# Weights split in place in three group buffers, scores in fp32, and the probabilities scaled by ScalarE

## What was changed

The two 16-bit parts of a weight now lie inside its own fp32 word: the word's upper two bytes, read as bf16, are the high part, and the difference is written as fp16 over the lower two. So the weights land by DMA straight in the group buffers, of which there are three instead of two; the staging ring and ScalarE's copies for the high parts are gone. Matmuls and VectorE read and write these parts with a stride of four bytes. The output projection's pieces land in 12 slots: nine in the group buffers as each of the last groups is used up, three in working space. The score matmuls take the query and key tiles in fp32 instead of three fp16 products, so VectorE's two subtractions for their low parts are gone. The scaling of the probabilities by the reciprocal row sum moves from one VectorE multiply to four ScalarE copies with a scale, ahead of the copies of the transposes. In VectorE's list the reciprocal of the row sums ("sp", with the weight piece hung on it) now stands before the query decay ("qd").

```diff
+def halves(words):
+    high = words.bitcast(BF16).rearrange("p (n two) -> p two n", two=2)[:, 1, :]
+    low = words.bitcast(F16).rearrange("p (n two) -> p two n", two=2)[:, 0, :]
+    return high, low
...
-    def high(act, k):
-        staged, dst, _ = parts(k)
-        act.wait_ge(w_in[k % STAGE], 16 * (k // STAGE + 1))
-        if PIECES[k][0] == "w":
-            positive(act, m.q_done, (PIECES[k][1] - 1) * TILES)
-        nc.scalar.activation(dst[0], staged, ACT.Copy).then_inc(w_high, 1)
...
     def low(dve, k):
-        staged, dst, _ = parts(k)
-        dve.wait_ge(w_high, k + 1)
-        nc.vector.tensor_tensor(dst[1], staged, dst[0], ALU.subtract).then_inc(w_ready, 1)
+        words, _, landed, turn = home(k)
+        high, low = halves(words)
+        dve.wait_ge(landed, 16 * turn)
+        nc.vector.tensor_tensor(low, words, high, ALU.subtract).then_inc(w_ready, 1)
...
     def load(eng, k):
...
+        if piece[0] == "w":
+            positive(eng, m.q_done, (piece[1] - 2) * TILES)
+        else:
+            eng.wait_ge(m.x_split, 2 * TILES)
...
-                wv = [m.Wg[g % 2][i][:, c, cols] for i in range(2)]
+                wv = [m.Wg[g % 3][i][:, c, cols] for i in range(2)]
...
-                    for i, (x, y) in enumerate(((0, 0), (0, 1), (1, 0))):
-                        mm(SC[:, 2 * hp + b, :], rows(x), KRT[:, y, own(b)], start=False, stop=(i == 2), skip_group_check=True)
+                    mm(SC[:, 2 * hp + b, :], QT[:, b, 2 * hp:2 * hp + 2, :].rearrange("p h t -> p (h t)"), KRT[:, own(b)],
+                       start=False, stop=True, skip_group_check=True)
...
+        def prob(n, p):
+            act.wait_ge(srs_ready, n + 1)
+            act.wait_ge(sexp_done, n + 1)
+            positive(act, pt_done, n - 1)
+            for j in range(4):
+                last = a(PR[:, p, j, :], Es[:, p, j, :], ACT.Copy, scale=srs[:, p, j:j + 1])
+            last.then_inc(p_ready, 1)
...
-        run([("qe", 1), ("se", 2), ("kvc", None), ("kg", None), ("o", 3), ("tc", 1), ("ke", None), ("d", None)],
-            [("qe", 1), ("se", 2), ("o", 3), ("tc", 1)],
+        run([("qe", 1), ("se", 2), ("kvc", None), ("kg", None), ("o", 3), ("pr", 2), ("tc", 1), ("ke", None), ("d", None)],
+            [("qe", 1), ("se", 2), ("o", 3), ("pr", 2), ("tc", 1)],
...
         def s_prob(n, p):
             dve.wait_ge(sexp_done, n + 1)
+            positive(dve, p_ready, n - 1)
             v.reciprocal(srs[:, p, :], ssum[:, p, :]).then_inc(srs_ready, 1)
-            dve.wait_ge(srs_ready, n + 1)
-            positive(dve, pt_done, n - 1)
-            v.tensor_tensor(PR[:, p], Es[:, p], srs[:, p, :].unsqueeze(2).broadcast_to([P, 4, POS]), ALU.mult).then_inc(p_ready, 1)
...
-        run([("qm", 1), ("ss", 2), ("qr", 1), ("qd", 1), ("sp", 2), ("kr", None), ("ktl", 1), ("qtl", 1), ("pta", 2)],
-            [("qm", 1), ("ss", 2), ("qr", 1), ("kd", None), ("qd", 1), ("sp", 2), ("ktl", 1), ("qtl", 1), ("pta", 2)],
+        run([("qm", 1), ("ss", 2), ("qr", 1), ("sp", 2), ("qd", 1), ("kr", None), ("pta", 2)],
+            [("qm", 1), ("ss", 2), ("qr", 1), ("kd", None), ("sp", 2), ("qd", 1), ("pta", 2)],
```

More of the change, by code:

```diff
@@ L33 @@
 AGW = ER + NE
-PARTS = (F16, BF16)
 SCORE = 1.0 / float(np.sqrt(DH))
@@ L65 @@
 FIRST_POOL = 2
-STAGE = 4
+RING = 3 * PAIRS
 SLOT = 2 * GW
+AUX_SEMS = 4
 WO_N = HEADS // 2
-WO_RING = 6
 WO_LAG = 4
[L73 to L82, removed]
+WO_PER = 3
+WO_THIRDS = [2, 0, 1]
+WO_SLOTS = 12
+WO_LOOP = 8
 WO_AHEAD = 4
@@ L497, in norm_stage, with home @@
                 high=high, low=low)
+def halves(words):
+    high = words.bitcast(BF16).rearrange("p (n two) -> p two n", two=2)[:, 1, :]
+    low = words.bitcast(F16).rearrange("p (n two) -> p two n", two=2)[:, 0, :]
+    return high, low
 def weights_stage(nc, io, m):
     sem = m.sem
[L505 to L509, removed]
+    w_in, aux_in = [sem(f"w_in{i}") for i in range(RING)], [sem(f"aux_in{i}") for i in range(AUX_SEMS)]
+    w_first, w_second, w_ready = sem("w_first"), sem("w_second"), sem("w_ready")
+    aux_turn = {a: i for i, a in enumerate(AUX)}
+    last_of_sem = {a: AUX[i - AUX_SEMS] for i, a in enumerate(AUX) if i >= AUX_SEMS}
+    def home(k):
         piece = PIECES[k]
@@ L513, in parts @@
             _, g, i = piece
[L514 to L518, removed]
+            words = m.Wg_words[g % 3][:, i * SLOT:(i + 1) * SLOT]
+            return words, io["wqkv"][g, :, 2 * i * GW:(2 * i + 2) * GW], w_in[(g * PAIRS + i) % RING], g // 3 + 1
+        turn = aux_turn[piece]
+        if piece[0] == "base":
+            words, src = m.base[:, piece[1] * HID:(piece[1] + 1) * HID], io["base"][piece[1]]
         elif piece == "ag":
-            dst, src = [m.AG[x].rearrange("p k n -> p (k n)") for x in range(2)], io["ag"]
+            words, src = m.AG_words[:], io["ag"]
         else:
-            dst, src = m.LB, io["lb"]
-        return ring[:, k % STAGE, 0:src.shape[-1]], dst, src
+            words, src = m.LB_words[:], io["lb"]
+        return words, src, aux_in[turn % AUX_SEMS], turn // AUX_SEMS + 1
     def split(eng, count):
@@ L531, in load @@
     def load(eng, k):
-        staged, _, src = parts(k)
-        split(eng, k - STAGE + 1)
-        eng.dma_start(staged, src).then_inc(w_in[k % STAGE], 16)
-    def high(act, k):
-        staged, dst, _ = parts(k)
-        act.wait_ge(w_in[k % STAGE], 16 * (k // STAGE + 1))
-        if PIECES[k][0] == "w":
-            positive(act, m.q_done, (PIECES[k][1] - 1) * TILES)
-        nc.scalar.activation(dst[0], staged, ACT.Copy).then_inc(w_high, 1)
+        piece = PIECES[k]
+        words, src, landed, _ = home(k)
@@ L543, in low_pool @@
+        if piece[0] == "w":
+            positive(eng, m.q_done, (piece[1] - 2) * TILES)
+        else:
+            eng.wait_ge(m.x_split, 2 * TILES)
+            if piece in last_of_sem:
+                split(eng, AUX_END[last_of_sem[piece]])
+        eng.dma_start(words, src).then_inc(landed, 16)
     def low_pool(pool, k):
-        staged, dst, _ = parts(k)
-        pool.wait_ge(w_high, k + 1)
-        nc.gpsimd.tensor_tensor(dst[1], staged, dst[0], ALU.subtract).then_inc(w_first, 1)
+        words, _, landed, turn = home(k)
@@ L548, in low_first @@
+        high, low = halves(words)
+        pool.wait_ge(landed, 16 * turn)
+        nc.gpsimd.tensor_tensor(low, words, high, ALU.subtract).then_inc(w_first, 1)
     def low_first(dve, k):
-        staged, dst, _ = parts(k)
-        dve.wait_ge(w_high, k + 1)
-        nc.vector.tensor_tensor(dst[1], staged, dst[0], ALU.subtract).then_inc(w_second, 1)
+        words, _, landed, turn = home(k)
+        high, low = halves(words)
+        dve.wait_ge(landed, 16 * turn)
+        nc.vector.tensor_tensor(low, words, high, ALU.subtract).then_inc(w_second, 1)
@@ L553, in low @@
     def low(dve, k):
-        staged, dst, _ = parts(k)
-        dve.wait_ge(w_high, k + 1)
-        nc.vector.tensor_tensor(dst[1], staged, dst[0], ALU.subtract).then_inc(w_ready, 1)
+        words, _, landed, turn = home(k)
+        high, low = halves(words)
+        dve.wait_ge(landed, 16 * turn)
+        nc.vector.tensor_tensor(low, words, high, ALU.subtract).then_inc(w_ready, 1)
     m.weights_split = split
-    return dict(load=load, high=high, low=low, low_first=low_first, low_pool=low_pool)
+    return dict(load=load, low=low, low_first=low_first, low_pool=low_pool)
@@ L565, in wo_weights_stage @@
 def wo_weights_stage(nc, io, m):
     sem = m.sem
-    wo_in = [sem(f"wo_in{i}") for i in range(2 * WO_EARLY)]
-    wo_high, wo_low = sem("wo_high"), sem("wo_low")
+    wo_in = [sem(f"wo_in{i}") for i in range(WO_SLOTS)]
+    wo_low = sem("wo_low")
     m.wo_used = sem("wo_used")
@@ L571, in wo_weights_stage @@
     D = Region(m.work, m.work_words)
-    m.late = D.take(WO_EARLY, N)
+    late = D.take(WO_PER, N)
     m.late_words = D.used
[L574 to L579, removed]
+    slots = [m.Wg_words[third][:, i * N:(i + 1) * N] for third in WO_THIRDS for i in range(WO_PER)] + [late[:, i, :] for i in range(WO_PER)]
+    m.WoS = [halves(words) for words in slots]
     def low_done(eng, x):
@@ L584, in load @@
     def load(eng, x):
[L585 to L589, removed]
+        if x >= WO_SLOTS:
+            eng.wait_ge(m.wo_used, x - WO_SLOTS + 1)
+        elif x < 3 * WO_PER:
+            eng.wait_ge(m.q_done, (KVH - 2 + x // WO_PER) * TILES)
         else:
             eng.wait_ge(m.o_copied, STEPS)
[L592 to L602, removed]
-    def low(dve, x):
[L605 to L609, removed]
+        eng.dma_start(slots[x % WO_SLOTS].rearrange("p (i n) -> p i n", i=2), io["wo"][x]).then_inc(wo_in[x % WO_SLOTS], 16)
+    def low(dve, x):
+        words = slots[x % WO_SLOTS]
+        high, low = m.WoS[x % WO_SLOTS]
+        dve.wait_ge(wo_in[x % WO_SLOTS], 16 * (x // WO_SLOTS + 1))
+        nc.vector.tensor_tensor(low, words, high, ALU.subtract).then_inc(wo_low, 1)
+    return dict(load=load, low=low, low_done=low_done)
 def attention_stage(nc, io, m):
```

(71 more changed lines are left out.)

## The program it belongs to

```python
h = tok(A_abslog, A_phase, x, 1024)                 # state-space features, 64 rows per batch entry
z = layernorm(h)
q, k, v = z @ Wq, z @ Wk, z @ Wv                    # 32 query heads, 8 key/value heads of 128
o_lin = gla_scan(softmax(q), softmax(k), v, log_sigmoid(k) / 16)
s = rope(q) @ rope(k).T / sqrt(128)                 # causal inside 64 rows
y = softmax(mask(s)) @ v
h = h + bf16(0.5 * y + 0.5 * o_lin) @ Wo
z = layernorm(h)
h = h + z @ base_w.T + base_b + 2 * lora(top2_gates(z @ gate_w.T), z)
```

## Where the time went without the edit

| | before |
|---|---|
| median of 3 runs | 367.75 us (367.26 to 368.61) |
| the profiled execution: time, span of its slowest core | 367.29 us, 365.5 us |
| TensorE busy | 306.1 us (84%) |
| VectorE busy | 280.7 us (77%) |
| ScalarE busy | 219.3 us (60%) |
| GpSimd busy | 29.9 us (8%) |
| mean granted TensorE clock, by core | 0.938 to 0.981 |

### Its profile

One profiled execution on the slowest core, in us unless ns is written; L12 is line 12 of the kernel. 1 busy time (PEld: TensorE's weight loads), 2 busy tenths in 40 slices (PEclk: granted clock), 3 DMA queues, 4 the chain that ended last, 5 costly groups with the idle time before them and its releaser, 6 DMA issues.

```text
span 365.5 us, 5869 instructions; the slowest of 8 cores (360.3 to 365.5 us)
## 1 busy us (share of the span) xinstructions
PE 306.1 (84%) x2041; PEld 180.6 (49%) x2041; DVE 280.7 (77%) x513; ACT 219.3 (60%) x550; POOL 29.9 (8%) x23
## 2 busy tenths in 40 slices
PE   1307448979889989899899899898579999999896
PEld 0006447457466466375565664663344444445452
DVE  2998966579899899899898987866856656746541
ACT  2928455748768868787787578558573446702100
POOL 0258910000000000000000000000000000003100
PEclk9999668989999999999999999999859999999999
DMA  6910252546347355464385410281343799400011
GB/s 143 311 60 3 84 177 56 150 132 214 115 147 221 122 177 201 143 184 142 137 252 169 134 55 0 82 264 35 117 195 115 224 309 325 178 0 2 0 59 57
DMA packets 10620, 50.19 MB, mean 137 GB/s; under 512 B 1696, under 2 KB 2432, under 8 KB 8544
## 3 DMA queue, kind: packets, MB, share of 16 engines
q1 hardware_dynamic: 10336, 49.42, 42.3%
q10 hardware_dynamic: 256, 0.40, 0.7%
HBM read 48.77 MB, written 1.05 MB: 136 GB/s over the span
## 4 chain that ended last, share of the span: by engine, by line
PE 52%; DVE 22%; ACT 11%; issue 11%; DMA 2%; DVEq 0%; ACTq 0%; SPq 0%
PE bank L1014 15%; PE bank L684 6%; PE bank L685 6%; PE bank L686 6%; ACT group L541 5%; PE bank L775 3%; DVE work L900 2%; PE bank L721 2%; PE bank L719 2%; DVE work L885 2%; DVE work L886 2%; DMA ident_bf<-in_ident_bf 2%; DVE group L556 2%; PE bank L763 1%; PE bank L1049 1%
## 5 line engine op out<-in xcount | busy, mean ns | idle before, releaser
L684 PE MATMUL bank<-group,x_high 128*128 128x256 f16 (+1 forms) x256 | 83.9, 328 | 1.5 <-DVE x_low L493 0.8
L685 PE MATMUL bank<-group,x_high 128*128 128x256 bf16 (+1 forms) x256 | 83.6, 327 | 0.0
L686 PE MATMUL bank<-group,x_low 128*128 128x256 f16 (+1 forms) x256 | 83.6, 326 | 0.0
L1014 PE MATMUL bank<-group,oT 128*128 128x512 f16 (+1 forms) x256 | 60.0, 394 | 3.2 <-DVE work L886 3.2
L556 DVE TENSOR_TENSOR group<-stage,group 128x1536 bf16<-128x1536 f32 x28 | 49.1, 1754 | 9.8 <-ACT group L541 9.7
L541 ACT ACTIVATE group<-stage 128x1536 f16<-128x1536 f32 x32 | 47.7, 1492 | 0.1
L1014 PEld LDWEIGHTS bank<-group,oT 128*128 128x128 bf16 x256 | 25.3, 101 | 35.0 <-DVE work L886 4.1
L684 PEld LDWEIGHTS bank<-group,x_high 128*128 128x128 f16 x256 | 25.1, 98 | 21.7 <-issue 8.7
L607 DVE TENSOR_TENSOR group<-stage,group 128x2048 bf16<-128x2048 f32 x12 | 27.4, 2287 | 10.2 <-ACT group L602 10.2
L686 PEld LDWEIGHTS bank<-group,x_low 128*128 128x128 f16 x256 | 25.2, 98 | 16.7
L685 PEld LDWEIGHTS bank<-group,x_high 128*128 128x128 f16 x256 | 25.2, 98 | 13.3
(11 more groups left out here) (190 smaller groups left out, 554.1 us busy)
## 6 DMA issues: line engine op xcount, KB each, us to landing
stage<-in_wqkv SPq DMA_DIRECT2D x32, 768.0 KB, 5.1
stage<-in_wo SPq DMA_DIRECT2D x12, 1024.0 KB, 7.3
stage<-in_base SPq DMA_DIRECT2D x8, 512.0 KB, 3.3
work<-in_wo SPq DMA_DIRECT2D x4, 1024.0 KB, 14.0
out_rows<-h_rows SPq DMA_DIRECT2D x4, 256.0 KB, 2.1
stage<-in_ag SPq DMA_DIRECT2D x1, 544.0 KB, 7.6
bias<-in_base_b SPq DMA_DIRECT2D x1, 512.0 KB, 12.7
stage<-in_lb SPq DMA_DIRECT2D x1, 512.0 KB, 3.4
```

The source lines that it names most:

```text
L684: mm(out, xh[:, c, tok], wv[0], start=(c == 0), stop=False, skip_group_check=True)
L685: mm(out, xh[:, c, tok], wv[1], start=False, stop=False, skip_group_check=True)
L686: last = mm(out, xl[:, c, tok], wv[0], start=False, stop=(c == KC - 1), skip_group_check=True)
L1014: last = nc.tensor.matmul(Y[t][y][:], m.oT[:, t, head, :], w, start=(head == 0 and part == 0), stop=(head == HEADS - 1 and part == 1))
```

## Expected

The prediction took TensorE's own work as a floor close below the present pace. From 367.75 us it took 3 for the loop, 3 for the first stage and 1.5 for the loop's end: about 360.5 us, between 352 and 370.

## On the chip

The kernel now needs 4.8% more time.

The changed kernel takes 385.62 us (median of 4 runs, 385.52 to 385.62) against 367.5 us (366.32 to 368.61) on the same chip: 1.048 times as long, 95% interval 1.046 to 1.051, 18.1 us slower.

The account below looks back on a forecast made before the run.

Parts of the forecast that it names:

- TensorE's waits in the loop could go: Attention loop: TensorE's removable waits, 2.5/50 of 220 us, about 11 us, set against 3 to 11 us of dearer scores.
- slower case: Whole kernel: fp32 scores cost 0.7 us a step, later query decay keeps TensorE's waits; about 374 us, slower's chance 0.21.
- VectorE no longer sets the pace: Attention loop: VectorE loses two subtractions and a multiply, about 1.3 us a step, so it stops limiting the loop.
- the fp32 scores cost 0.2 to 0.7 us more a step: Attention loop: eight fp32 passes take 0.7 to 1.2 us against 0.52 us a step, adding 3 to 11 us in 16 steps.
- the projections cost what they did: Projection matmuls: the forecast counted no added time for them, without saying so.
- the first stage becomes 3 us shorter: First stage: ScalarE's weight copies go, one of 1.49 us in the chain, two counted, saving 3 us.
- the loop's end and what follows win 1 to 2 us: Loop's end: VectorE and ScalarE drain less and output weights land earlier, 1 to 2 us; projection stays bound by TensorE.

## Afterwards

### Why the prediction was wrong

The main cause of the slowdown is the place of the weight pieces in VectorE's list. In the changed kernel two subtractions a group, 1.97 us each, stand ahead of the query decay, and TensorE's transposes wait for that decay 1.95 us a group. With the pieces moved behind the decay, and nothing else, the changed kernel took 369.3 us instead of 385.6: 16.3 of the 18.1 us. The same misplacement made alone in the kernel before took it from 367.4 to 388.2 us.

Two things stand beside that. The kernel before had 1.37 us a group of this wait already, which the change was to win; the order kept it and added 0.58 us. And TensorE's own work grew from 23.9 to 25.6 us a group, 0.98 us by the fp32 scores and 0.69 us by projections that read weights with a stride of four bytes. That work takes up nearly all that the mended order wins: with the pieces moved the loop took 177.0 us, against 178.4 us in the kernel before. With the pieces moved and the scores in fp16 as well, the kernel took 365.1 against 367.4 us.

Point by point:

- That TensorE's waits in the loop could go, worth about 11 us: here the prediction failed. It said in words that the weight piece now stands ahead of the query decay and holds it back, and gave that no price, neither in the sum nor in its slower case, which kept the waits as they were. The waits grew from 1.37 to 1.95 us a group. The price was in the trace of the kernel before: a piece of 1.75 us lands in front of the very instruction that TensorE was waiting for.
- That VectorE no longer sets the pace, since it loses about 1.3 us a step: it lost about 0.75 us. Its busy time a group fell from 23.8 to 22.3 us, in part because each of the four subtractions of projection weights a group became 0.22 us dearer, a term that the prediction left out. By load it was still right (47.0 to 40.3 us busy of 50) and beside the point. VectorE idles elsewhere, and between the scores and the query decay it has a fixed list to run. That stretch became longer while the total became shorter.
- That the fp32 scores cost 0.2 to 0.7 us more a step: right, 0.49 us. With the fp16 scores put back alone the loop ended at 253.7 us instead of 260.7, and the kernel took 379.4 and 381.5 us in two runs.
- That the projections cost what they did: an unstated step, and wrong. A matmul of 512 columns is followed after 0.226 instead of 0.216 us, one of 256 after 0.114 instead of 0.109 us; with packed columns read out of the same buffers both went back. In the output projection (256 matmuls) and the feed-forward base (96) the same 0.010 us would make 3.5 us, by an estimate from that spacing.
- That the first stage becomes 3 us shorter: right in kind, 2.1 us.
- That the loop's end and what follows win 1 to 2 us: wrong. It lost 5.5 us (117.6 to 123.1 us), and TensorE's waits there did not grow (8.1 to 7.1 us in sum), although one is new: the last transpose waits 2.0 us, with two pieces of output weights ahead of the last softmax in VectorE's list instead of one. By estimate the strided reads make about 3.5 and the scores of the last two steps about 1; the rest stays open. The estimate is not confirmed: with the pieces moved, the scores in fp16 and packed reads together, one core at a clock of 0.962 still took 121.8 us for that stretch.
- The named slower case, 374 us, had the right two ingredients, scores and query decay, and was 12 us short, since it let the decay keep the waits and not lengthen them, and had no stride in it.

### What to carry to other kernels

In a software-pipelined loop, ask of every piece of filler work what it stands in front of, however idle its engine is on average. In the kernel before, a piece of 1.75 us moved ahead of the query decay cost TensorE 1.66 us in the step where it was already waiting for that decay, and 0.38 us in the step where the decay had been 1.4 us early. Price a reordering of a list like an added operation, less the slack of what it delays. The list's end wants the same question: here a second piece of output weights ahead of the last softmax came with a new wait of 2.0 us, which no run took out. And when the pacing engine is 95% full, add up its own work first: relief of the other engines can win no more than its waits (1.4 us of a group's 25.3 here), while a dearer layout (0.69 us) or a wider type (0.98 us) adds to its work.

### What the runs showed of the hardware

TensorE's moving operand is dearer with a stride. 16-bit columns four bytes apart cost 0.226 against 0.216 us for 512 columns (5%) and 0.114 against 0.109 us for 256, at a granted clock of 1.00; packed reads out of the same buffers gave 0.216 and 0.109 us again, and the wide spacing stands also where DMA moved nothing. The Trainium skill, in "SBUF — State Buffer", section "Door 1: The DMA port swizzle", says of 16-byte lines that as long as two accesses or more fall in a line the bandwidth is full, and that bf16 may be strided by up to 8 elements for free. Here a stride of 2 elements, four accesses to a line, was nearly free and not quite; the measurement decides.

VectorE's subtraction is dearer in place: 1973 ns for 1536 elements with the 16-bit operand and result four bytes apart and inside the fp32 words that it reads, against 1755 ns with both packed and in another buffer, and 2598 against 2287 ns for 2048 elements, 12 and 14% more. No run tells apart the read's part from the write's, or the stride's from that of writing into the buffer that is read.

An fp32 product of 64 columns costs more than its columns alone: eight passes took 0.94 us, 0.117 us each. By columns alone one pass would take 0.09 us, an estimate from the 256-column passes of the values' product (5.6 us for 16, so 0.35 x 64/256). The weight loads of the 64-column passes were busy 4.6 us for 38, 0.12 us each, which fits the loads setting the pace; that was not tried by itself. The same scores as twelve fp16 matmuls took 0.45 us.

TensorE's granted clock dipped in the kernel before with the pieces moved ahead of the decay: where it waited 3.4 us a group instead of 1.37, stretches of 5 us between 105 and 255 us were granted 0.59 to 0.86, in four of six groups, while the unchanged kernel was granted 1.00 there.
